# One wide bias product per PSUM bank, three fused DVE operations in the series and logarithm, shifted first and last chains, and a new order of issue

### Which function is being tuned?

```python
# layer 0: SchNet filter network
h = ssp(einsum(exp(coeff * (adj - offsets)**2), W1) + b1)
y = einsum(r @ Wa.T, (h @ W2.T + b2) * adj * adj)      # over neighbours
y = ssp(y @ Wd1.T + bd1) @ Wd2.T + bd2
# layer 1: hyperbolic attention; q holds logmap(h_i, h_j) for all pairs
a = sigmoid(silu(q @ att_w1.T + att_b1) @ att_w2.T + att_b2)
s = sum_j(a * x_loc * adj)
s = silu(concat(x_self, s) @ mlp_w1.T + mlp_b1) @ mlp_w2.T + mlp_b2 + x_self
out = expmap(s, h); out = expmap0(silu(logmap0(out)))   # artanh, norms, projections
# layer 2: degree-normalised product; layer 3: mean of messages
x2 = (d_norm * adj * d_norm) @ x @ W + b
x3 = concat(x, where(deg > 0, adj.T @ (x @ Ws) / max(deg, 1) + x @ Wr, 0)) @ W_upd
```

### What was edited?

`per_tile_and_bias` fills the whole bank with the bias by one product of 512 columns, whose stationary operand is the first column of the identity, broadcast, and adds the four tile products to it. `series` leaves its last addition of 1 to the operation behind it, `blend` is three fused operations in place of four, and the same holds for the pairs (`bT`, 512 columns). `SHIFT` moves whole chains of the first and last groups by some ticks. Almost all yields of all five engine programs have new values; samples are shown.

```diff
 FILLS = {
-    "lead": (("y0", 18.875), ("y1", 21.5625), ("t0", 25.8125), ("t1", 25.8125), ("m0", 34.4375),
-             ("m1", 47.875), ("d", 47.875)),
-    "pair": (("h0", 3.1875), ("h1", 3.1875), ("g", 5.5), ("y", 5.5), ("r0", 8.4375), ("r1", 8.4375),
-             ("r2", 8.4375), ("r3", 12.125)),
-    "mix": (("u0", 4.125), ("u1", 4.125), ("v0", 15.5625), ("v1", 16.8125), ("s0", 16.8125), ("s1", 21.875),
-             ("a0", 21.875), ("a1", 21.875), ("z0", 22.1875), ("z1", 22.1875)),
-    "last": (("l0", 7.125), ("l1", 7.125), ("k0", 11.375), ("k1", 11.375), ("t0", 32.1875), ("t1", 37.8125),
-             ("p0", 37.8125), ("p1", 37.8125), ("p2", 42.5), ("p3", 42.5), ("q0", 42.5), ("q1", 47.75),
-             ("e0", 47.75), ("e1", 49.4375)),
+    "lead": (("y0", 19.75), ("y1", 19.75), ("t0", 23.4375), ("t1", 23.4375), ("m0", 33.1875),
+             ("m1", 44.4375), ("d", 44.4375)),
+    "pair": (("h0", 5.25), ("h1", 5.25), ("g", 5.25), ("y", 5.25), ("r0", 9.5), ("r1", 9.5), ("r2", 9.5),
+             ("r3", 11.6875)),
+    "mix": (("u0", 5.6875), ("u1", 5.6875), ("v0", 15), ("v1", 16.25), ("s0", 16.25), ("s1", 21.5),
+             ("a0", 21.5), ("a1", 21.5), ("z0", 22.875), ("z1", 22.875)),
+    "last": (("l0", 7.3125), ("l1", 7.3125), ("k0", 11.5), ("k1", 12.125), ("t0", 27.875), ("t1", 34.8125),
+             ("p0", 34.8125), ("p1", 34.8125), ("p2", 43.9375), ("p3", 43.9375), ("q0", 43.9375),
+             ("q1", 46.8125), ("e0", 46.8125), ("e1", 49.8125)),
 }
 AHEAD = {"last": -2, "mix": -1, "pair": 1, "lead": 2}
+SHIFT = {("lead", 0): -4.25, ("lead", 1): 8.875, ("lead", 2): 4.5, ("pair", 0): -3.1875, ("pair", 1): 4.125, ("mix", 6): -0.0625, ("mix", 7): 1.3125, ("last", 5): -0.1875, ("last", 6): -0.75, ("last", 7): 9.5}
 FIRST_SLOT, PARTS = -2, 16
 MAGIC = float(0x5f3759df)
 MIN_SQ = 1e-30
 B_ROWS = ("mean", "var", "r2", "m2", "svar", "sr2", "sm2", "d4", "rstd", "ir2", "im2", "h1", "h2", "h3", "w1", "w2", "w3", "n1", "n2", "i1", "i2", "z", "zm", "ratio",
-          "q", "zr", "o", "w", "msk", "t", "p", "f", "s15", "s16", "s17", "s18", "s19", "s22", "x2", "x2_1",
+          "q", "zr", "o", "w", "t", "p", "f", "s15", "s16", "s17", "s18", "s19", "s22", "x2", "x2_1",
           "c1", "c2", "e1", "e4", "p2", "p3")
 F_ROWS = ("s0", "n1", "hu", "x2_1", "sn1", "lam", "in1", "f", "ff", "num", "den", "cu", "ch", "n2", "e1", "sn2",
-          "in2", "pr", "z", "zi", "zm", "ratio", "q", "zr", "o", "w", "msk", "n3", "sn3", "in3", "sc", "half", "sq")
+          "in2", "pr", "z", "zi", "zm", "ratio", "q", "zr", "o", "w", "n3", "sn3", "in3", "sc", "half", "sq")
...
 def run(chains, attention):
     live = []
     for slot in range(FIRST_SLOT, GROUPS + 3):
-        live += [Paced(chains[c](slot + ahead), slot * TICKS) for c, ahead in AHEAD.items() if 0 <= slot + ahead < GROUPS]
+        live += [Paced(chains[c](slot + ahead), slot * TICKS + SHIFT.get((c, slot + ahead), 0)) for c, ahead in AHEAD.items() if 0 <= slot + ahead < GROUPS]
         for tick in range(TICKS):
             attention(slot, tick, 0 <= slot < GROUPS)
...
         def per_tile_and_bias(n, lhs, rhs, bias, h):
             free(n)
+            PE.matmul(bank(n), ident[:, 0:1].broadcast_to([P, P]), bias[:].unsqueeze(1).broadcast_to([P, HALF_GT, P]),
+                      start=True, stop=True)
             for k in range(HALF_GT):
-                PE.matmul(bank(n)[:, k, :], ones[0:1, :], bias[0:1, :], start=True, stop=False)
-                last = PE.matmul(bank(n)[:, k, :], lhs(h * HALF_GT + k), rhs, start=False, stop=True)
+                last = PE.matmul(bank(n)[:, k, :], lhs(h * HALF_GT + k), rhs, start=False, stop=True,
+                                 skip_group_check=True)
             last.then_inc(s_fill, 1)
 
...
-            yield 18.25
+            yield 22.0625
             A.wait_ge(b["sum2"], g + 1)
             for h in range(2):
                 taken(A, num[f"m{h}"])
             A.activation(bH[:], bMX[:], ACT.Square).then_inc(b["msq"], 1)
-            yield 51.75
+            yield 49.25
             A.wait_ge(b["ratio"], g + 1)
             A.activation(sB("w"), sB("ratio"), ACT.Ln).then_inc(b["ln"], 1)
-            yield 53.9375
+            yield 50.5625
             A.wait_ge(b["targ"], g + 1)
             A.activation(sB("t"), sB("f"), ACT.Tanh).then_inc(b["tanh"], 1)
 
         def pair(g):
             num = numbers("pair", g)
             for h in range(2):
-                yield (3.4375, -28.25)[h]
+                yield (5.0625, -26.125)[h]
...
                 ts(o, q, 1.0 / 11, ALU.mult)
                 for k in (9, 7, 5, 3):
                     stt(o, o, 1.0 / k, q, ALU.add, ALU.mult)
-                ts(o, o, 1.0, ALU.add)
-
-            def blend(o, w, q, msk):
-                tt(w, w, o, ALU.subtract)
-                ts(msk, q, SMALL_SQ, ALU.is_ge)
-                tt(w, w, msk, ALU.mult)
-                tt(o, o, w, ALU.add)
+
+            def blend(o, w, q):
+                stt(w, w, 1.0, o, ALU.subtract, ALU.subtract)
+                stt(w, q, SMALL_SQ, w, ALU.is_ge, ALU.mult)
+                stt(o, o, 1.0, w, ALU.add, ALU.add)
 
...
-            yield 43.9375
+            yield 31.4375
             series(sB("o"), sB("q"))
-            yield -32.875
+            yield -69.5
             tt(sB("e1"), sB("n2"), sB("n2"), MU)
             taken(V, num["d"])
             tt(sB("d4"), sB("d4"), sB("rstd"), MU)
-            yield -3.0625
+            yield 13.75
             V.wait_ge(b["ln"], g + 1)
             stt(sB("w"), sB("w"), 0.5, sB("zr"), MU, MU)
-            yield -163.3125
-            blend(sB("o"), sB("w"), sB("q"), sB("msk"))
-            yield -176.1875
+            yield -70.75
...
             series(e1, e3)
-            yield -161.1875
-            tt(e1, e1, e2, MU)
+            yield -133.9375
+            stt(e1, e1, 1.0, e2, AD, MU)
             tt(cs_all[:, g, :], e1, x2_1, MU, gives=(b["lin"], g))
-            yield -233.5
+            yield -225.125
...
-            yield -35.875
+            yield -62.0625
             ts(bT[:], bq[:], 1.0 / 11, MU)
-            for k, at in ((9, -163.875), (7, -49.25), (5, -36.625), (3, -72.0625)):
+            for k, at in ((9, -223), (7, -88.5), (5, -265.875), (3, -77.75)):
                 yield at
                 stt(bT[:], bT[:], 1.0 / k, bq[:], AD, MU)
-            yield 24.5
-            ts(bT[:], bT[:], 1.0, AD)
-            yield -28.125
+            yield 21.9375
             V.wait_ge(b["z"], g + 1)
             own_p.before(V)
             V.tensor_scalar(bz[:], ba[:], 0.1, None, MA).then_inc(*own_p.gives())
             recip(bz[:], bz[:])
-            yield 19.5625
+            yield -22.6875
             V.wait_ge(b["lns"], g + 1)
             stt(by[:], bm[:], -0.5, by[:], MU, AD)
             tt(by[:], by[:], bz[:], MU)
-            yield -36.4375
-            blend(bT[:], by[:], bq[:], bm[:])
-            yield -214.1875
+            yield -42.8125
+            blend(bT[:], by[:], bq[:])
+            yield -188.25
             tt(bT[:], bT[:], bden[:], MU, gives=(b["T"], g))
             tt(bm[:], bT[:], of_pairs(x2_1), MU, gives=(b["m"], g))
...
             series(sF("o"), sF("q"))
-            yield -6.25
+            yield -152.125
             V.wait_ge(f["ln"], g + 1)
             stt(sF("w"), sF("w"), 0.5, sF("zr"), MU, MU)
-            yield -188.375
-            blend(sF("o"), sF("w"), sF("q"), sF("msk"))
-            yield -250.5
+            yield -429.0625
+            blend(sF("o"), sF("w"), sF("q"))
...
```

More of the change, by code:

```diff
@@ L922, in lead @@
             nodes = slice(g * GT, (g + 1) * GT)
-            yield 26.875
+            yield 27.5
             taken(SP, number["lead", g, "y1"])
             SP.dma_start(d["x1"][:, nodes, :], bX[:]).then_inc(d_x1, 16)
-            yield -30.75
+            yield -38.5625
             if g + 1 < GROUPS:
@@ L942, in pair @@
             if g == 0:
-                yield -45
+                yield 8.25
                 load_rows(0)
-            yield 42.0625
+            yield 39.375
             SP.wait_ge(b["vt"], g + 1)
@@ L991, in last @@
             nodes = slice(g * GT, (g + 1) * GT)
-            yield 19
+            yield 13.875
             if g + 1 < GROUPS:
@@ L1207, in lead @@
             num = numbers("lead", g)
-            yield 25.8125
+            yield 25.25
             A.wait_ge(b["xc"], g + 1)
@@ L1237, in pair @@
             A.activation(bMX[:], bHT[:], ACT.Square).then_inc(b["hsq"], 1)
-            yield 5.875
+            yield -2.875
             evacuate(num["g"], ba[:], scale=-2.0, bias=1.0)
-            yield -3.125
+            yield -52.8125
             filled(A, num["y"])
@@ L1260, in mix @@
             for h in range(2):
-                yield (5.8125, -7.75)[h]
+                yield (5.9375, 7.125)[h]
                 evacuate(num[f"u{h}"], half(fSQ, h))
             for h in range(2):
-                yield (15.625, 17)[h]
+                yield (15.25, 17.125)[h]
```

(104 more changed lines are left out.)

119 lines of the change are left out of this document (61 added, 58 removed).

### Where does the old version spend its time?

How to read it: one execution, slowest core, us unless ns; L and a number is a source line. 1 busy time by engine, 2 the same in 40 slices (tenths; PEclk the granted TensorE clock), 3 DMA queues, 4 the chain that set the end, 5 groups by cost and what they waited for, 6 DMA issues and landing times. The chain is left out here.

```text
span 2781.3 us, 63446 instructions
## 1 busy us (share of the span) xinstructions
PE 2473.5 (89%) x25488; PEld 1229.5 (44%) x25488; DVE 2236.3 (80%) x3819; ACT 2066.1 (74%) x1938; POOL 1768.6 (64%) x1149
## 2 busy tenths in 40 slices
PE   4899999999999999999985588899898989898973
PEld 2333333333333333333334355455555555555543
DVE  6699898989989899898986756788888787874546
ACT  5888888888888888888853476767667777776641
POOL 0798898889989898898871344454545453555321
PEclk9999999999999999999995699999999999999976
DMA  8799898998989899999921466565555555576520
GB/s 232 172 200 202 194 198 195 201 201 192 203 194 201 193 202 199 196 197 197 199 68 56 86 122 126 100 125 101 126 101 117 106 108 112 104 115 110 75 53 19
DMA packets 312068, 410.29 MB, mean 148 GB/s; under 512 B 91488, under 2 KB 284640, under 8 KB 286688
## 3 DMA queue, kind: packets, MB, share of 16 engines
q1 hardware_dynamic: 311776, 406.23, 69.8%
HBM read 368.38 MB, written 35.65 MB: 145 GB/s over the span
## 5 line engine op out<-in xcount | busy, mean ns | idle before, releaser
L684 POOL TENSOR_TENSOR f_gate<-rfT,f_sq 128x1024 f32<-128x1024 f32 x512 | 1217.7, 2378 | 227.3 <-DVE f_prod L699 153.1
L617 PE MATMUL PS<-f_h,w_W2T 64*64 64x512 f32 x8192 | 998.9, 591 | 10.0 <-PE PS L617 1.9
L699 DVE SCALAR_TENSOR_TENSOR f_prod<-PS,b2l,f_gate 128x1024 f32<-128x1024 f32 x512 | 657.4, 1284 | 146.7 <-PE PS L617 110.9
L1192 ACT ACTIVATE a_silu<-PS,c_att_b 128x1024 f32<-128x1024 f32 x512 | 544.4, 1110 | 218.0 <-PE PS L1022 215.9
L579 ACT ACTIVATE f_h<-PS,c_b 128x1024 f32<-128x1024 f32 x512 | 556.3, 1113 | 167.3 <-PE PS L599 166.5
L691 DVE TENSOR_REDUCE yT<-f_prod 128x16 f32<-128x1024 f32 x512 | 618.8, 1209 | 0.0
L1334 POOL TENSOR_TENSOR a_outer<-a_by_i,a_by_j 128x256 f32<-128x256 f32 x512 | 355.3, 719 | 413.1 <-PE PS L1022 399.8
L617 PEld LDWEIGHTS PS<-f_h,w_W2T 64*64 64x64 f32 x8192 | 341.1, 133 | 561.4 <-issue 437.7
L599 PE MATMUL PS<-f_gauss,W1two 64*64 64x512 f32 x4096 | 546.1, 595 | 7.1 <-ACT f_gauss L566 4.8
L1022 PE MATMUL PS<-a_outer,a_rows 32*128 32x128 f32 x8192 | 395.0, 299 | 121.1 <-ACT a_silu L1192 82.6
L1022 PEld LDWEIGHTS PS<-a_outer,a_rows 32*128 32x128 f32 x8192 | 319.4, 197 | 339.5 <-issue 147.4
(11 more groups left out here) (244 smaller groups left out, 2288.5 us busy)
## 6 DMA issues: line engine op xcount, KB each, us to landing
f_gauss<-in_adj SPq DMA_DIRECT2D x128, 1024.0 KB, 11.6
f_sq<-adj_sq SPq DMA_DIRECT2D x256, 512.0 KB, 8.6
a_rows<-hw_d SPq DMA_DIRECT2D x1024, 64.0 KB
hw_d<-b_xc SPq DMA_DIRECT2D x16, 512.0 KB, 4.3
hw_d<-b_sq SPq DMA_DIRECT2D x16, 512.0 KB, 6.4
b_x<-in_x SPq DMA_DIRECT2D x8, 512.0 KB, 4.0
x_d<-b_x SPq DMA_DIRECT2D x8, 512.0 KB, 7.3
h_d<-b_h SPq DMA_DIRECT2D x8, 512.0 KB, 6.6
```

Source lines behind the costliest of these rows:

```text
L617: PE.matmul(post("message", c)[rows[b], n, :], W2T[rows[k], rows[fh]], hidden(c, n)[rows[k], b, :], start=not second, stop=bool(second)).t ...
L684: GP.tensor_tensor(by_pair(GATE[c % GATE_BUFS][:]), rf, by_pair(squares), ALU.mult).then_inc(s_gate, 1)
L699: V.scalar_tensor_tensor(PR[c % PR_BUFS][:], post("message", c).rearrange("p b n -> p (b n)"), b2l[:, c % 2:c % 2 + 1], GATE[c % GATE_BUFS ...
L1192: A.activation(SI[p % SI_BUFS][:], PS[:, first:first + 2, :].rearrange("p b n -> p (b n)"), ACT.Silu, bias=cols["att_b1"][:]).then_inc(s_s ...
```

### How long did it take before?

| | before |
|---|---|
| median of 3 runs | 2779.19 us (2771.51 to 2786.45) |
| the profiled execution | 2783.16 us, its span 2781.3 us |
| PE busy | 2473.5 us (89%) |
| DVE busy | 2236.3 us (80%) |
| ACT busy | 2066.1 us (74%) |
| POOL busy | 1768.6 us (64%) |
| starts of the 8 closing Tanh of a slot (L1198), first and last | 1693.1 and 2666.5 us |
| one steady slot, (2666.5 - 1693.1) / 7 | 139.1 us |

### What was predicted before the run?

The prediction took PE to bound the second stage's slots. Of 71 us shed by PE, some 50 would shorten slots and the two ends bring about 6 more, order neutral: 2779 - 56 = 2723 us, between 2680 and 2760.

### Did it help?

The kernel now needs 2.5% less time.

The kernel after takes 2709.53 us (median of 4 runs, 2702.02 to 2713.88) against 2779.74 us before: ratio 0.9748, 95% interval 0.9729 to 0.9767, a gain of 70 us. In the profiled executions the span went from 2781.3 to 2700.1 us, 81 us less; the execution profiled of the kernel after was its fastest (2702.02 us), so the two medians are the better measure of the size, the profiles of where it lies.

What follows compares the result with a forecast made beforehand.

Steps and rivals of the forecast that it cites:

- PE bounds the second stage: Second stage, from about 1,480 us: PE is fullest, 145.4 of 160 us, so removing PE work inside a slot should shorten it.
- The fills shed 71 us, from 4.57 to 2.35 us each: PE's 32 fills: one wide product at 1.07 us plus four tile products at 320 ns, replacing 4.57 us a fill.
- The assumption that broadcast operands are free: Wide bias product in the fills: broadcast operands add no cost, so it takes 1.07 us like another 512-column product.
- Of 71 us some 50 shorten the slots: Second-stage slots: some 50 us of PE's 71 come back; first chains' fills lie ahead of the first slot, returning little.
- The discount: From 71 to some 50 us: latency rules ahead of the first slot, and DVE is tight though not the limit.
- DVE sheds 3 us a slot, 23 us in all, and does not set the pace: DVE in each slot: falls from 116 to about 113 us, against a possible 130 us slot; not the limit, but tight.
- The forecast's slot of 139 us: Slot length before the change, 139 us; it would be 130 us if all of PE's 9 us came back.
- Shorter chains and shifts at the two ends bring 6 us, the order nothing: Two ends: shorter serial chains and shifted chains bring about 6 us more; the new order is neutral on average.
- The neutral order: Order of issue, worked out anew: neutral on average, adding nothing to the forecast gain of 56 us.
- A quieter clock could add to it: PE's granted clock: could add an unsized gain, since part of the 4.57 us a fill ran at the lower clock.
- The way to the other side, new stalls of PE behind DVE from the new order: Eight slots: 11 us each of new PE waits eat the 71 us, about 2800 us; slower by over 0.5% had chance 0.05.

### Why was the prediction right in way and range, and where its sizes were off?

The main cause: the bias of each PSUM bank was added by one-row products that alternated with tile products of 128 rows, and PE, which set the pace of the slots, paid for each alternation. With the wide product alone put into the kernel before, it took 2717.5 us against 2779.4; 62 of the 70 us are its work. With the same one-row products kept but grouped ahead of the tile products it took 2717.3 us. The fused DVE operations on top of the wide product brought it to 2709.2 us, 8 us less by the medians and 6 by the ratios to the kernel before (0.9775 and 0.9752, whose intervals overlap), and the new order with the shifts added nothing (2709.5 us).

Point by point, in the order of the forecast (2723 us, 2680 to 2760; measured 2709.5):

- **PE bounds the second stage.** Right. PE's busy time fell by 84.9 us and the span by 81.2, while PE's idle time stayed (307.8 and 311.5 us). With the wide product alone PE shed 71.7 us and the kernel took 62 us less: most of what PE shed came back as time.
- **The fills shed 71 us, from 4.57 to 2.35 us each.** Right: 76.7 us, from 4.57 to 2.17. The forecast priced the tile products at what the same shape costs elsewhere, 320 ns, and not at what they cost beside one-row products, 606 ns in one of the two groups and 36.4 us / 64 = 569 ns in the other; this was the step that mattered, as over half of the saving is in products that did not change (75.2 to 34.3 us). They cost 268 ns a tile after. The assumption that broadcast operands are free held: the wide product took 1.07 us, as priced.
- **Of 71 us some 50 shorten the slots.** This is the mis-sized term. The wide product alone gave 62 us for 72 us of PE. The discount had been for latency outside the full slots and for DVE near its limit; neither took that much. In the profile of the wide product alone the seven slots between the first and the last closing Tanh shrank by 55.6 us (973.4 to 917.8), and 10.8 us more came from outside them, where the forecast had given the fills little: 3.5 us ahead of the first Tanh and 7.3 us behind the last.
- **DVE sheds 3 us a slot, 23 us in all, and does not set the pace.** The size was too high: the fused operations took 14.0 us off DVE's busy time when put alone into the kernel before, 13.6 on top of the wide product and 13.2 in the new order. The two 512-column operations had been taken at the 954 ns of a two-input addition, but those that went were a mask and an addition of a constant, 426 and 418 ns in the trace of before:

```profile
L1414 DVE TENSOR_SCALAR b_pm<-b_pq 128x512 f32<-128x512 f32 x8 | 3.4, 426 | 0.3
L1414 DVE TENSOR_SCALAR b_pt<-b_pt 128x512 f32<-128x512 f32 x8 | 3.3, 418 | 0.0
```

  That DVE in the end shed 27.7 us, over 3 us a slot, is luck: with the new order and the shifts alone it shed 27.0 us by as many operations. Nor is it shown that DVE does not set the pace: in a slot of after it was busy 118.3 us of 133.0 and PE 120.3. The fused operations alone were worth 12 us; PE's idle time fell by 7.4 us with them and its busy time by 8.1, and on top of the wide product by 4.4 and 3.1. So chains of DVE hold PE up somewhat, and why PE's busy time fell too is open. The forecast's slot of 139 us was a mean of seven; those in the middle took 145 us, with DVE busy for 121 to 122.
- **Shorter chains and shifts at the two ends bring 6 us, the order nothing.** Order and shifts, which were not run apart, pulled the first slot's end 10 us earlier in the profiles compared, but the medians with and without them are equal, 2709.5 and 2709.2 us. What came beyond the wide product is 6 to 8 us, near the forecast's 6, but from the fused operations: about half of it lay in the slots (917.8 to 913.3 us), the rest ahead of the first Tanh (1689.6 to 1685.7), and nothing behind the last. The neutral order was right for the short fills only: with the one-row products kept, the new order and the shifts made the kernel 15 us slower, at 2794.3 us, with PE busy 17 us more by as many records.
- **A quieter clock could add to it.** It did. In slots of before the granted clock fell to 0.50 in the midst of the alternating pairs, while PE never idled, and a pair went from 0.83 to 1.45 us. The mean clock of a slot rose from 0.92 or 0.93 to 0.96. At the full clock a fill takes 3.39 us before and 1.84 after, 32 x 1.55 = 50 us in all; the other 27 of the 76.7 us are put down to fills that ran at the lower clock, in the slots and ahead of the first. So by this estimate about a third of what the fills shed is the clock's share.
- **The way to the other side, new stalls of PE behind DVE from the new order.** The order does cost time with long fills, but not by stalls: PE's idle time with the order and shifts alone was 304.3 us (307.8 before), and its busy time was up by 17 us. Of the 17 us, 6 are in the fills themselves (152.4 against 146.1 us), 7 in `dots` (298.1 against 290.9) and 4 in `inputs` (398.7 against 395.0). The granted clock was lower in every run of this kernel than in any of the kernel before beside it, 0.928 to 0.932 against 0.933 to 0.939, so the clock can have part in it; how much is not settled.

On the cause of the alternation's cost: in the trace of before the four records of a pair take 0.83 us from start to start, 0.21 us each, at the full clock; grouped, eight one-row records took 0.99 us and eight tile records 1.08, 0.12 and 0.14 us each. The other difference between alternating and grouped products is that each tile product adds onto the bias product right ahead of it. Nothing of the cost is left for this, if a change of form costs about the same whichever the forms: elsewhere in before the same eight 128-row records, which add onto nothing, took 0.89 us among their own form and 1.08 between products of two other forms, a surplus of 0.19 us, and a tile product of the alternating fills took 0.42 us where two records among their own form take 0.22, a surplus of 0.20.

The Trainium skill, "TensorEngine Tiling (Array Packing)", section "Key Properties", says that a change of tiling mode, unlike a change of tile within one, drains TensorE. The grouped run agrees, as it has one change of form within a fill in place of seven and is as fast as the wide product. No run here shows the drain itself, nor the mode in which a product stands.

### What carries over to other kernels?

When a product costs much more in one place than the same shape does elsewhere in the same trace, look at what stands between its repeats: here small one-row products made their neighbours twice as dear. Put products of the same array form next to each other, or give the small one the form of its neighbours. The wide product did this and kept all the biases, which the grouped one-row products, each with a start of its own in the same bank, did not. An order of issue should be judged together with the work it was made for: this one was worth nothing with the new fills and cost 15 us with the old.

### What did the runs show of the hardware that was not expected?

- The granted clock fell to its lower level while PE was busy without a gap: from 2020 to 2040 us of the kernel before PE shows 20.0 us busy, and the clock of the four stretches of 5 us was 1.00, 0.79, 0.50 and 0.68. What PE did as it fell was alternate between one-row and 128-row products. The alternation is not needed for it: with the one-row products grouped the clock fell too in such a fill, to a mean of 0.66 from 2000 to 2005 us, with PE busy for all 5.00 us. With the wide product, in two slots of after, the same fills stand at a clock of 1.00.
- A broadcast stationary operand (one column of the identity, read 128 times) and a broadcast moving operand cost nothing extra: the wide bias product took 17.1 us / 16 = 1.07 us, as the plain product of 128x512 in the MLP did before (17.1 us / 16).
- Grouped one-row products take as long as 128-row ones: 8 records in 0.99 us (1985.22 to 1986.21) against 8 in 1.08 us.
- One DVE operation that no edit touched, a scalar_tensor_tensor of 128x512 float32 in the chain of the pairs, took 2155 ns in the mean before, 923 with the wide product alone and 775 with the new order alone. Why is open.
